# Another order of the engines' turns in a two-chunk pipeline, with extra transposes ahead of the first scores

**Profile.** The page is one execution under the profiler, slowest core; times in us unless marked ns, Lnnn a source line. Parts: engine busy times, 40 slices in busy tenths (PEclk is TensorE's granted clock), DMA queues, the critical chain, the costliest instruction groups (busy, mean ns, idle before and its releaser), DMA issues.

```text
span 240.3 us, 7508 instructions
## 1 busy us (share of the span) xinstructions
PE 224.0 (93%) x3038; PEld 182.7 (76%) x3038; DVE 202.5 (84%) x459; ACT 130.2 (54%) x293; POOL 118.0 (49%) x123
## 2 busy tenths in 40 slices
PE   7589599599999999999999999999999999999993
PEld 7357477578788878888787878888787878777671
DVE  3897998999999989998899979997899889883411
ACT  2437437157557663757366654776375636365540
POOL 2457383645464934492746635492662315316060
PEclk9979999889999999999999999999999999999999
DMA  5797000000000000000001000100001000101011
GB/s 153 188 295 196 4 3 1 3 3 3 3 3 3 3 0 3 24 27 0 4 0 46 3 3 0 45 4 3 3 0 49 0 3 0 46 1 46 0 44 44
DMA packets 12449, 7.55 MB, mean 31 GB/s; under 512 B 1792, under 2 KB 11392, under 8 KB 12416
## 3 DMA queue, kind: packets, MB, share of 16 engines
q1 hardware_dynamic: 11264, 6.75, 10.2%
q10 hardware_dynamic: 1152, 0.33, 0.6%
HBM read 4.98 MB, written 2.10 MB: 29 GB/s over the span
## 4 chain that ended last, share of the span: by engine, by line
PE 87%; DVE 4%; ACT 4%; issue 3%; POOL 1%; ACTq 0%; POOLq 0%
PE ffn_ps L372 25%; PE score_ps L276 12%; PE score_ps L314 7%; PE ffn_ps L361 6%; PE score_ps L385 6%; PE misc_ps L333 6%; PE misc_ps L338 5%; PE misc_ps L302 4%; PE misc_ps L276 4%; PE misc_ps L346 3%; PE misc_ps L295 3%; PE misc_ps L296 3%; PE score_ps L281 2%; DVE row_max L675 2%; ACT v_bd L497 1%
## 5 line engine op out<-in xcount | busy, mean ns | idle before, releaser
L372 PE MATMUL ffn_ps<-h,w 128*128 128x512 f32 x256 | 66.5, 403 | 0.0
L590 POOL TENSOR_TENSOR rs<-ve,minus_half 128x2 f32<-128x2 f32 x32 | 24.0, 750 | 84.3 <-DVE ve L659 84.3
L372 PEld LDWEIGHTS ffn_ps<-h,w 128*128 128x128 f32 x256 | 46.1, 188 | 10.6 <-DVE h L685 1.1
L675 DVE TENSOR_REDUCE row_max<-score_ps 128x8 f32<-128x512 f32 x64 | 41.5, 680 | 5.1 <-PE score_ps L314 4.9
L486 ACT ACTIVATE probs<-score_ps 128x512 f32<-128x512 f32 x64 | 36.2, 604 | 16.7 <-PE score_ps L276 16.6
L609 POOL TENSOR_TENSOR h<-h_full,h 128x512 fp32r<-128x512 f32 x24 | 30.8, 1292 | 24.6 <-ACT h L481 24.6
L680 DVE TENSOR_TENSOR shifted<-score_ps,row_max 128x512 f32<-128x512 f32 x64 | 41.4, 677 | 0.0
L276 PE MATMUL score_ps<-ident,shifted 128*128 128x128 f32 x256 | 34.6, 281 | 4.2 <-DVE shifted L680 4.2
L276 PEld LDWEIGHTS score_ps<-ident,shifted 128*128 128x128 f32 x256 | 30.4, 146 | 5.7 <-DVE shifted L680 4.7
L597 POOL TENSOR_TENSOR k_bd<-k_nat,own_head 128x1024 f32<-128x1024 f32 x16 | 30.3, 1896 | 5.6 <-ACT k_nat L513 5.6
L700 DVE RECIPROCAL inv_den<-misc_ps 128x256 f32<-128x256 f32 x16 | 27.9, 1744 | 0.5 <-PE misc_ps L338 0.5
(11 more groups left out here) (77 smaller groups left out, 321.2 us busy)
## 6 DMA issues: line engine op xcount, KB each, us to landing
out_dram<-x_all SPq DMA_DIRECT2D x8, 256.0 KB, 2.6
x_all<-in_x_dram SPq DMA_DIRECT2D x1, 512.0 KB, 7.1
ctx_all<-in_ctx_dram SPq DMA_DIRECT2D x1, 512.0 KB, 6.4
x_all<-in_x_dram SPq DMA_DIRECT2D x2, 128.0 KB, 3.2
ctx_all<-in_ctx_dram SPq DMA_DIRECT2D x2, 128.0 KB, 3.2
k_sb<-in_L_ffn_k_dram SPq DMA_DIRECT2D x1, 256.0 KB, 5.1
x_all<-in_x_dram SPq DMA_DIRECT2D x1, 256.0 KB, 6.2
ctx_all<-in_ctx_dram SPq DMA_DIRECT2D x1, 256.0 KB, 6.6
```

Of the source, the lines that this page charges most:

```text
L372: mm = pe.matmul(ps_of(f"l1_{m}")[:], w1[:, k, m * P:(m + 1) * P], h1[:, part, k, :], start=(k == 0 and part == 0), stop=(k == FM - 1 and ...
L675: dve.tensor_reduce(row_max[u][:], by_row(score_ps[u]), AX.X, ALU.max).then_inc(max_made[u], 1)
```

**Starting point.**

| | before |
|---|---|
| median of three runs (lowest, highest) | 244.65 us (242.18, 244.73) |
| profiled execution: time, span | 242.02 us, 240.3 us |
| TensorE busy | 224.0 us, 93% |
| VectorE busy | 202.5 us, 84% |
| ScalarE, GpSimd busy | 130.2 us, 118.0 us |
| TensorE busy in 0:10, 10:20, 20:30 | 6.88, 7.69, 6.97 us |
| TensorE busy in 30:40, 40:50, 50:60 | 9.14, 7.56, 9.66 us |
| TensorE busy in 60:230, 230:240 | 169.99, 6.11 us |
| chain that ended last | TensorE 87%, VectorE 4%, ScalarE 4% |
| granted TensorE clock | 0.986 of full speed |

**Reference program.**

```python
x = x + cross_attention(layernorm(x), ctx, ctx)     # 16 heads of 8
x = x + ffn(layernorm(x))

def cross_attention(q_in, k_in, v_in):
    q, k, v = (heads(t @ w.T + b) for t, w, b in ...)
    p = softmax(q @ k.T / sqrt(8))
    return join(p @ v) @ w_o.T + b_o

def ffn(x):                                         # weights are +1 or -1
    h = s0 * concat(x, -x) @ sign(k0)               # 256 -> 512
    h = s1 * (relu(h) * 2) @ sign(k1)               # 512 -> 512
    return s2 * (relu(h) * 2) @ sign(k2)            # 512 -> 128
```

**Patch.** The operations stay the same; each engine's list of a turn is put in another order, and some operations move to a turn earlier or later. The users of the PSUM banks are listed anew to match. On TensorE the front of a pair's first chunk moves from turn i to turn i+1, and the first two quarters of layer1 move from the turn after layer0 to the same turn. Twenty transposes of the identity are added in turn 1, ahead of the first chunk's scores. The lists of ScalarE are reordered in the same manner (left out here).

```diff
@@ -46,20 +46,21 @@
 LAG = 5
+WARM = 20
 BY_POOL = 3
 BANKS = {
-    "misc0": [("pv_a", 2), ("wo_a", 2), ("qk_b", 1), ("front_t_a", 0), ("v_b", 1), ("qk_a", 0)],
-    "misc1": [("xn2_t_a", 3), ("xn2_t_b", 3), ("v_a", 1), ("pv_b", 2), ("wo_b", 2)],
-    "score0": [("scores_a", 1), ("scores_b", 1)],
-    "score1": [("scores_a", 1), ("scores_b", 1)],
-    "score2": [("y", 5), ("scores_a", 1), ("scores_b", 1)],
-    "score3": [("front_t_b", 1), ("scores_a", 1), ("y_t", 4), ("scores_b", 1)],
+    "misc0": [("front_t_a", 1), ("pv_a", 2), ("wo_a", 2), ("pv_b", 2), ("wo_b", 2)],
+    "misc1": [("xn2_t_a", 3), ("v_b", 2), ("xn2_t_b", 3), ("v_a", 1), ("front_t_b", 1), ("qk_b", 1)],
+    "score0": [("scores_b", 2), ("scores_a", 1)],
+    "score1": [("scores_b", 2), ("scores_a", 1)],
+    "score2": [("scores_b", 2), ("qk_a", 1), ("y_t", 4), ("scores_a", 1)],
+    "score3": [("scores_b", 2), ("y", 5), ("scores_a", 1)],
     "ffn0": [("l1_2", 4), ("l0_0", 3), ("l0_2", 3), ("l1_0", 3)],
-    "ffn1": [("l1_1", 4), ("l1_3", 4), ("l0_1", 3), ("l0_3", 3)],
+    "ffn1": [("l1_3", 4), ("l0_1", 3), ("l0_3", 3), ("l1_1", 3)],
 }
 LOADS = [(0, 1), (1, 2), (2, 4), (4, 8), (8, 16)]
@@ -398,71 +399,74 @@
             turn(ffn_ps[0], 0, w_nat, 4).then_inc(w_turned, 1)
 
             for i in range(turns):
-                if live(i - 2):
+                if live(i - 3):
+                    turn_xn2(first(i - 3))
+                if live(i - 4):
+                    layer1(i - 4, 2, 0)
+                if live(i - 1):
+                    turn_front(first(i - 1))
+                if live(i - 2):
+                    scores(second(i - 2))
                     values(first(i - 2))
+                    turn_scores(second(i - 2), 2)
+                    project_v(second(i - 2))
+                if live(i - 4):
+                    layer1(i - 4, 2, 1)
+                    layer1(i - 4, 3, 0)
+                if live(i - 1):
+                    project_qk(first(i - 1))
+                if live(i - 3):
+                    turn_xn2(second(i - 3))
+                if live(i - 2):
+                    turn_scores(second(i - 2), 3)
+                    turn_scores(second(i - 2), 1)
+                if live(i - 4):
+                    layer1(i - 4, 3, 1)
+                if live(i - 1):
+                    project_v(first(i - 1))
+                if live(i - 5):
+                    turn_y(i - 5)
+                if live(i - 3):
+                    layer0(i - 3, 0)
+                if live(i - 4):
+                    layer2(i - 4, 0)
+                if live(i - 3):
+                    layer0(i - 3, 1)
+                if live(i - 4):
+                    layer2(i - 4, 1)
+                if live(i - 2):
+                    turn_scores(second(i - 2), 0)
+                    project_out(first(i - 2))
+                if live(i - 3):
+                    layer0(i - 3, 2)
+                    layer0(i - 3, 3)
+                if live(i - 1):
+                    if i == 1:
+
+                        keep_warm(WARM, ffn_ps[0])
+                    scores(first(i - 1))
+                if live(i - 2):
+                    values(second(i - 2))
                 if i == 1:
 
                     pe.wait_ge(bv_made, 1)
                     pe.matmul(ffn_ps[1][:, 0:P], bv_rep[:], wo_t[:], start=True, stop=True).then_inc(bo_made, 1)
-                if live(i - 3):
-                    turn_xn2(first(i - 3))
-                if live(i - 4):
-                    layer1(i - 4, 0, 1)
-                    layer1(i - 4, 1, 0)
-                    layer1(i - 4, 1, 1)
-                    layer1(i - 4, 2, 0)
-                    layer1(i - 4, 2, 1)
-                if live(i - 2):
-                    turn_scores(second(i - 2), 2)
-                    turn_scores(second(i - 2), 3)
-                    turn_scores(second(i - 2), 0)
-                if live(i - 3):
-                    turn_xn2(second(i - 3))
-                if live(i - 5):
-                    turn_y(i - 5)
-                if live(i - 2):
-                    turn_scores(second(i - 2), 1)
                 if live(i - 1):
                     turn_front(second(i - 1))
-                if live(i - 4):
-                    layer1(i - 4, 3, 0)
-                if live(i - 2):
-                    project_out(first(i - 2))
-                if live(i - 1):
-                    scores(first(i - 1))
-                    project_v(first(i - 1))
-                if live(i - 4):
-                    layer1(i - 4, 3, 1)
-                if live(i - 3):
-                    layer0(i - 3, 0)
+                if live(i - 3):
+                    layer1(i - 3, 0, 0)
+                    layer1(i - 3, 0, 1)
+                    layer1(i - 3, 1, 0)
+                    layer1(i - 3, 1, 1)
                 if live(i - 1):
                     project_qk(second(i - 1))
-                if live(i - 2):
-                    values(second(i - 2))
-                if live(i):
-                    turn_front(first(i))
-                if live(i - 1):
+                    turn_scores(first(i - 1), 0)
                     turn_scores(first(i - 1), 3)
                     turn_scores(first(i - 1), 1)
-                    project_v(second(i - 1))
+                if live(i - 2):
+                    project_out(second(i - 2))
+                if live(i - 1):
                     turn_scores(first(i - 1), 2)
-                    turn_scores(first(i - 1), 0)
-                if live(i - 4):
-                    layer2(i - 4, 0)
-                if live(i - 3):
-                    layer0(i - 3, 1)
-                    layer0(i - 3, 2)
-                if live(i - 4):
-                    layer2(i - 4, 1)
-                if live(i):
-                    project_qk(first(i))
-                if live(i - 2):
-                    project_out(second(i - 2))
-                if live(i - 3):
-                    layer0(i - 3, 3)
-                    layer1(i - 3, 0, 0)
-                if live(i - 1):
-                    scores(second(i - 1))
 
 
         @block.scalar
...
@@ -618,31 +621,31 @@
             rstd(1, ve1, rs1, ve1_done, rs1_done)
 
             for i in range(turns):
-                if live(i) and i > 0:
-                    rstd(first(i), ve1, rs1, ve1_done, rs1_done)
+                if live(i - 2) and i > 2:
+                    normalise(pool, second(i - 2), xn, mv1, rs1, rs1_done, xn_done, front_turned)
+                if live(i - 5):
+                    lo_h2(i - 5, 2)
+                if live(i - 2):
+                    spread_k(first(i - 2))
+                if live(i - 1) and i > 1:
+                    rstd(first(i - 1), ve1, rs1, ve1_done, rs1_done)
+                    normalise(pool, first(i - 1), xn, mv1, rs1, rs1_done, xn_done, front_turned)
+                if live(i - 3):
+                    rstd(first(i - 3), ve2, rs2, ve2_done, rs2_done)
+                if live(i - 2):
+                    spread_k(second(i - 2))
+                if live(i - 3):
+                    rstd(second(i - 3), ve2, rs2, ve2_done, rs2_done)
+                if live(i - 2):
+                    bias_x(first(i - 2))
+                if live(i - 4):
+                    lo_h2(i - 4, 0)
                 if live(i - 2):
                     bias_x(second(i - 2))
-                if live(i) and i > 0:
-                    normalise(pool, first(i), xn, mv1, rs1, rs1_done, xn_done, front_turned)
-                if live(i - 4):
-                    lo_h2(i - 4, 0)
-                if live(i - 2):
-                    rstd(first(i - 2), ve2, rs2, ve2_done, rs2_done)
-                if live(i - 1):
-                    spread_k(second(i - 1))
-                if live(i - 4):
-                    lo_h2(i - 4, 2)
-                if live(i) and i > 0:
-                    rstd(second(i), ve1, rs1, ve1_done, rs1_done)
-                    normalise(pool, second(i), xn, mv1, rs1, rs1_done, xn_done, front_turned)
-                if live(i - 2):
-                    rstd(second(i - 2), ve2, rs2, ve2_done, rs2_done)
-                if live(i):
-                    spread_k(first(i))
-                if live(i - 3):
-                    lo_h2(i - 3, 1)
-                if live(i - 1):
-                    bias_x(first(i - 1))
+                if live(i - 4):
+                    lo_h2(i - 4, 1)
+                if live(i - 1) and i > 1:
+                    rstd(second(i - 1), ve1, rs1, ve1_done, rs1_done)
 
 
         @block.vector
...
@@ -766,73 +769,76 @@
             dve.tensor_scalar(bv_rep[:], ones[:], bv_c[:, 0:1], None, ALU.mult).then_inc(bv_made, 1)
 
             for i in range(turns):
-                if live(i - 1) and i > 1:
-                    stats1(first(i - 1))
-                if live(i - 3):
-                    add_attention(first(i - 3))
+                if live(i - 3):
                     stats2(first(i - 3))
                 if live(i - 2):
+                    find_max(first(i - 2), 0)
```

(324 more changed lines are left out.)

**After the run.** Change in run time: +2.6%.

| | before | changed |
|---|---|---|
| median (lowest to highest) | 243.42 us (242.0 to 244.73) | 249.58 us (248.2 to 249.76) |
| ratio, with 95% interval | | 1.0255 [1.0201, 1.0309] |
| span of the profiled execution | 240.3 us | 245.7 us |
| TensorE, VectorE busy | 224.0, 202.5 us | 223.4, 207.7 us |
| granted TensorE clock | 0.986 | 0.995 |

The account below looks back on a forecast made before the run. The prediction took TensorE to set the time from about 55 us on, with gains only in fill and drain: 244.65 - 3 - 1 + 0.5 = about 241; predicted 241.0 us, between 236.5 and 244.6.

Parts of the forecast that it names:

- An order can win next to nothing in the steady part; it can only lose there.: Steady turns: TensorE is busy without a gap, pieces giving some 26.2 of 26.4 us, so reordering gains almost nothing.
- A tile is asked for too early: Steady turns: score banks and h remainders asked for just as delivered; 0.7 us wait in eight turns, 247 us; chance 0.11.
- the sum: Whole kernel: 244.65 - 3 - 1 + 0.5 = about 241 us, with no term for waits in the steady turns.
- The fill's gain of about 3 us: Pipeline fill: dense TensorE work from about 49 instead of 56 us, less some 4 us of work not yet done.
- three helps: Fill: earlier second front and projections, xn2 remainder ahead of chunk 2's 1.75 us reciprocal, layer1 after layer0 in one turn.
- the earlier second scores: Fill: second front and projections come sooner behind the first scores, so chunk 1's scores start about 1.3 us earlier.
- the xn2 remainder: Fill, VectorE: the two-chunk remainder, which releases layer0, moves ahead of chunk 2's 1.75 us reciprocal.
- The transposes may spare up to 1 us.: Fill: 20 identity transposes during the k_bd wait may keep the clock up, sparing up to 1 of the first scores' 2.01 us.
- The drain may give back 1 us: Pipeline drain: 1 us may be regained, as only a few layer1 matmuls cover the last chunk's layernorm.

**Why the prediction was wrong.**

The forecast was 241.0 us, a little faster than before; the kernel took 249.58 us, 2.5% slower.

**The cause of the loss.** The new lists let instructions of VectorE and GpSimd meet. In each of four steady turns VectorE comes to the two instructions that normalise the first chunk's xn2, the feed-forward's input (at 142.08 us in one of them), and 0.10 us later GpSimd starts its key spreading (k_bd, 1.99 us). The pair then takes 2.17 us instead of 0.6, ending with the GpSimd instruction, and TensorE, which begins its turn with the transposes of that tile, waits 0.89 us. With these four turns, 1.05 us in each of two earlier turns with the same meeting, 0.17 us elsewhere and 1.83 us for the last chunk in the drain, where the pipeline empties, that is 7.7 us of waiting in eight places; before there was none. With all lists as changed, and only GpSimd made to start after the normalise, the kernel took 243.29 us instead of 249.58, or 1.0030 of the kernel before instead of 1.0255; with the drain's meeting avoided too, 242.16 us, or 0.9996. With the meeting left in, but the transposes of that tile moved behind 0.93 us of TensorE's other work, it took 244.28 us, or 1.0051.

The loop that sets the turn can be read off the changed kernel. From the start of the h1 remainder on VectorE (133.28 us) to the end of the normalise (144.27) are 11.0 us, from there through TensorE and ScalarE to the next turn's h1 remainder (160.58) 16.3: together 27.3, the measured turn. Without the 1.57 us of delay it would be 25.7 us, less than the 26.19 us that a turn then took; TensorE's own work would rule again, as it does with GpSimd held back.

On this the Trainium skill, in "SBUF — State Buffer", section "Who interferes with whom", says that VectorE and GpSimd share a pair of SBUF ports under an exclusive lock which an fp32 `tensor_scalar` between SBUF tiles can need, and that whichever of the two comes second stands still until the other's instruction ends. The traces agree: of the pair's two instructions, each 0.34 us when undisturbed, one got through and the other took up to 2.06 us. Which of the two came second can't always be told from the start times: at 87.37 us the pair began 0.09 us ahead of k_bd, and still its first instruction was the one that took 2.06 us. The same section says that a VectorE instruction with at most one SBUF input and outside the two-port modes doesn't contend. The changed kernel agrees there too: in a later k_bd, 127.24 to 129.14 us, VectorE's h2 remainder, which reads PSUM and one SBUF tile, took 0.69 us, as ever.

**"An order can win next to nothing in the steady part; it can only lose there."** This held: a turn took 26.4 us before and 26.19 us with the changed lists and the meeting avoided. (The pieces that the forecast listed add up to 26.1 us, not 26.2.)

**"A tile is asked for too early"** was named as the way to a slower kernel, with 0.7 us in each turn and 247 us. The size was near (0.89 us a turn, 249.58 us), but the mechanism was another: the wait was laid to score banks and h remainders, and a kernel slower by over 1% had a chance of 0.11. The step that failed is that the sum put the waits of the turns at nothing, without a reason; they came to 5.8 us. With GpSimd held back they are 0.2 us, so next to nothing would have been right, had VectorE's instructions kept the length they had in the kernel before. An order also decides which instructions of VectorE and GpSimd run at the same time, and with it their lengths. The trace before showed it: there the normalise of the second chunk took 1.56 us beside an h2 remainder in GpSimd, against 0.59 us for the first chunk's, and VectorE's least and greatest length of that line were 334 and 1306 ns. TensorE had no wait for these instructions there.

**The fill's gain of about 3 us** was there, but the number came out by luck. The last gap of TensorE in the fill ended at 50.82 us before, where the forecast took 56, and at 46.95 us in the changed kernel: 3.9 us earlier, where the forecast had 7, less 4 of work not yet done. TensorE's last transposes began at 236.13 and 241.59 us, 5.46 us later; its waits in between grew from 0.68 to 9.03 us, by 8.35. So only 5.46 + 3.87 - 8.35 = 1.0 us of work was put off, and the fill was worth about 2.9 us. Of its three helps, the earlier second scores gave 0.8 us instead of 1.3 (20.86 against 21.67 us), and the xn2 remainder came 3.4 us earlier.

**"The transposes may spare up to 1 us."** The sum took all of it. The first scores went from 2.01 to 1.12 us, as forecast: from 12 to 14 us the granted clock was 1.00 of full speed, the upper of its two levels, where it had been 0.52, nearly all at the lower one, after a wait of 1.28 us for k_bd. It bought nothing: the second scores began at 20.86 us with the transposes and 20.91 us in the same kernel without them. In between VectorE set the pace, as it still had to make w0 (the first layer's weights) before the first row maxima. A meeting stood in its way there too: its first `tensor_scalar` for w0, 128x3, took 1.47 us from 10.41 us beside GpSimd's first k_bd (9.95 to 11.84 us), and the like instruction behind it 0.15 us. The kernel before has one as well (1.80 us for a 128x3 instruction from 10.15 us), so this is no part of the loss.

**"The drain may give back 1 us"**, of which the sum took 0.5, was too small: the drain's new waits are 2.5 us. TensorE waited 1.83 us for the last normalise, which took 2.51 us beside three h2 remainders in GpSimd, and 0.69 us more for an h remainder. The first of these was the same kind of meeting: with those remainders held back the normalise took 0.60 us and the wait was gone.

With both meetings avoided the kernel came out level with the one before (0.9996), not 1% below it as the fill would allow. Holding GpSimd back has a price of its own: in the fill TensorE then waited 1.2 us for k_bd (0.3 us in the changed kernel), and in the drain 0.96 us for an h remainder (0.69). In the profiled execution of that kernel the granted clock was 0.50 from 20 to 22 us (1.00 in the changed kernel), and its second scores began 0.6 us later. What took the rest of the fill's 2.9 us is open. An order without meeting and without holding was not tried.

**What to carry to other kernels.**

When the order of work changes, the lengths of VectorE's and GpSimd's instructions can't be taken over unseen: look in the old trace for lines whose longest instruction is a multiple of the median, find the partner on the other engine, and see where the new order puts the two. A delay of that kind costs little or nothing as long as the reader of the tile has other work first. So put a normalise of VectorE like this one (fp32 `tensor_scalar`s between SBUF tiles) away from GpSimd's long instructions where TensorE waits for it, or put a step of TensorE's work between: 0.93 us of layer1 ahead of the transposes brought 249.58 us down to 244.28.

**What the runs showed of the hardware that was not expected.**

- Half a microsecond decides. The pair of 0.6 us that began 0.10 us ahead of k_bd took 2.17 us; begun 0.57 us ahead, in a turn of the kernel without the twenty transposes, it took 0.60 us. VectorE paid nearly all: k_bd took 1.99 us in the meeting and 1.90 us alone.
- With the meeting avoided, a turn took 26.19 us, 0.2 us less than before the change, for the same matmuls. Why is open.
